# Moving the next pair's key projection behind the second block of scores in a six-stage transformer kernel

### Which function is being tuned?

```python
normed = x * jax.lax.rsqrt(jnp.mean(x * x, axis=-1, keepdims=True) + EPS)
qkv = normed @ W_qkv.T + b_qkv
qkv = qkv.reshape(*qkv.shape[:-1], N_HEADS, D_HEAD, 3)
q, k, v = (qkv[..., 0], qkv[..., 1], qkv[..., 2])
scores = jnp.einsum('bqhd,bkhd->bhqk', q, k)
scores = jnp.where(causal_mask, -jnp.inf, scores)
attn = jax.nn.softmax(scores, axis=-2)
z = jnp.einsum('bhqk,bkhd->bqhd', attn, v)
return z.reshape(*z.shape[:-2], N_HEADS * D_HEAD) @ W_o.T + b_o
```

### What was edited?

TensorE's program for a pair issues the key projection of the next pair after blocks 2 and 3 of the scores, instead of ahead of them. The programs of the other engines, the waits and the banks are the same.

```diff
                     if g >= 2 or not first:
                         output(T, g - 2)
+
+                    scores(T, g, 2, first)
+                    scores(T, g, 3, first)
+
                     if more:
                         project(T, g + 1, 1)
-
-                    scores(T, g, 2, first)
-                    scores(T, g, 3, first)
-
                     if g == 0 and first:
```

### What did one profiled run look like?

One profiled execution on the slowest core, in us unless ns is written; L12 is line 12 of the kernel. 1 busy time (PEld: TensorE's weight loads), 2 busy tenths in 40 slices (PEclk: granted clock), 3 DMA queues, 4 the chain that ended last, 5 costly groups with the idle time before them and its releaser, 6 DMA issues. The chain is left out here.

```text
span 1551.6 us, 23144 instructions
## 1 busy us (share of the span) xinstructions
PE 1367.3 (88%) x6058; PEld 779.7 (50%) x6058; DVE 968.2 (62%) x2990; ACT 792.0 (51%) x2041; POOL 346.1 (22%) x555
## 2 busy tenths in 40 slices
PE   6999999799999999999999699999966767886675
PEld 4555555445545454555544355555534445654443
DVE  4455556366666666666665345555569995658996
ACT  4444445256666666666666344444544443444442
POOL 2111102012111111121111111010136651015663
PEclk9999999899999999999999899999988898988987
DMA  6000000000000000000000000000000000000001
GB/s 182 1 1 1 0 1 1 1 1 1 1 1 1 1 1 2 0 1 1 1 1 1 1 1 1 1 0 1 1 0 1 0 1 1 1 1 1 1 0 55
DMA packets 13209, 10.32 MB, mean 7 GB/s; under 512 B 1640, under 2 KB 11568, under 8 KB 13104
## 3 DMA queue, kind: packets, MB, share of 16 engines
q1 hardware_dynamic: 13104, 9.15, 2.2%
HBM read 7.05 MB, written 2.10 MB: 6 GB/s over the span
## 5 line engine op out<-in xcount | busy, mean ns | idle before, releaser
L1121 ACT ACTIVATE arena<-bank,nmax 128x512 f32<-128x512 f32 (+3 forms) x512 | 264.0, 529 | 194.0 <-DVE nmax L1020 194.0
L1020 DVE CUSTOM_DVE_ANT_0 bank<-bank,mask_kq 128x512 f32<-128x512 f32 (+3 forms) x512 | 236.3, 524 | 190.2 <-PE bank L895 190.2
L538 DVE SCALAR_TENSOR_TENSOR tbuf<-bank,wb 128x512 f32<-128x512 f32 x256 | 176.8, 691 | 237.4 <-PE bank L771 231.8
L778 PE MATMUL bank<-hbuf,downT 128*128 128x512 f32 x512 | 273.6, 617 | 0.0
L681 ACT ACTIVATE hbuf<-tbuf 128x512 f32<-128x512 f32 x256 | 160.8, 628 | 187.6 <-DVE tbuf L538 181.6
L769 PE MATMUL bank<-yT_hi,upT_hi 128*128 128x512 f32 x256 | 187.4, 732 | 0.0
L895 PE MATMUL bank<-q,k 64*128 64x512 f32 (+3 forms) x1024 | 175.6, 461 | 5.6 <-DVE k L1012 3.9
L1178 POOL TENSOR_TENSOR vscaled<-arena,rinv 128x512 f32<-128x512 f32 x64 | 66.7, 1043 | 459.4 <-DVE rinv L1025 459.4
L904 PE MATMUL bank<-arena,vscaled 128*64 128x512 f32 (+3 forms) x1024 | 151.9, 439 | 0.0
L895 PEld LDWEIGHTS bank<-q,k 64*128 64x128 f32 x1024 | 90.3, 188 | 90.1 <-issue 44.2
L1414 PE MATMUL bank<-fdT,arena 128*128 128x128 f32 x384 | 69.4, 325 | 67.1 <-ACT arena L1353 67.1
(11 more groups left out here) (179 smaller groups left out, 2363.9 us busy)
## 6 DMA issues: line engine op xcount, KB each, us to landing
out_dram<-x_res SPq DMA_DIRECT2D x1, 2048.0 KB, 8.7
arena<-in_L_attn_W_qkv_dram SPq DMA_DIRECT2D x3, 512.0 KB, 9.7
arena<-in_L_ffn_w_down_dram SPq DMA_DIRECT2D x1, 1024.0 KB, 8.3
arena<-in_L_attn_W_o_dram SPq DMA_DIRECT2D x1, 512.0 KB, 6.9
x_res<-in_L_attn_x_dram SPq DMA_DIRECT2D x1, 256.0 KB, 2.8
arena<-in_L_ffn_w_down_dram SPq DMA_DIRECT2D x1, 176.0 KB, 3.0
arena<-in_L_ffn_w_gate_dram SPq DMA_DIRECT2D x2, 64.0 KB, 6.1
arena<-in_L_ffn_w_up_dram SPq DMA_DIRECT2D x2, 64.0 KB, 2.4
```

Of the source, the lines that this page charges most:

```text
L538: nc.vector.scalar_tensor_tensor(tbuf[g % 3][:, :], bank[g % 3][:, :], 0.0, wb[g // CPE % 2][:, :], ALU.max, ALU.mult).then_inc(s["t"], 1)
L778: nc.tensor.matmul(bank[3 + n % 2][:, :], downT[:, c, :], hbuf[g % G % 3][:, :], start=c == 0, stop=c == CH - 1)\
L1020: nc.vector.tensor_tensor_reduce(bank[c % 4][:, 0:w], bank[c % 4][:, 0:w], mask_kq[:, 0:w], -1.0, FAR, ALU.add, ALU.min, nmax[g % 2][:, m: ...
L1121: nc.scalar.activation(prob[g % 2][:, h, ROWS[kt]:ROWS[kt + 1]], bank[c % 4][:, 0:S - kt * P], ACT.Exp, scale=-1.0, bias=nmax[g % 2][:, m: ...
```

### How fast was the old version?

| what | value |
|---|---|
| time, median of 3 | 1546.84 us (1546.56 to 1550.07) |
| the profiled execution | 1553.31 us, span 1551.6 us |
| busy PE, DVE, ACT, POOL | 88%, 62%, 51%, 22% |
| first attention's scores | from 289.8 to 857.1 us |

### Faster or slower?

Run time went up by 2.0%.

The kernel with the change took 1578.56 us in the median of 4 runs (1576.32 to 1580.98), against 1546.86 us (1546.56 to 1550.07) before: a ratio of 1.020, with a 95% interval of 1.018 to 1.022, or 31.7 us more.

The account below looks back on a forecast made before the run. A pair's loop of about 8.9 us was bound by TensorE's queue with the chain through VectorE and ScalarE. A net loss of 0.44 to 0.55 us over 63 projections, less 2.8 us, gave about 30 us: 1577 us, range 1566 to 1588.

Parts of the forecast that it names:

- the wait would change its name and not go away: TensorE before the second scores: the 13.5 us wait for the query's bias goes, but it then waits for the second exponential.
- TensorE's queue sets the pair together with the way through VectorE and ScalarE: Steady-state loop per pair of heads: about 8.9 us, set by TensorE's queue and the chain through VectorE and ScalarE.
- The other side: VectorE and ScalarE set the loop, so earlier second scores save two waits, 16.3 us, to about 1530.5 us; chance of faster 0.04.
- The sum: Net loss per pair on TensorE: exposed key projection less the earlier second scores, 0.44 to 0.55 us.
- the earlier start: Second block of scores on TensorE: starts 0.26 us earlier, once the second exponential is over.
- the projection in the open: Key projection on TensorE after the second scores: no longer hidden by the second exponential, costs 0.70 to 0.81 us a pair.
- the wait for the key's bias: TensorE's waits for the key's bias, 2.8 us in all, may go, and are taken off the loss.
- the key's bias would not delay the next pair: Key's bias still comes ahead of the next pair's scores, as the attend matmuls lie between.

### Why was the prediction right?

**The forecast was slower, by about 30 us; the change cost 31.7 us (1546.86 to 1578.56 us).** The cause is lost overlap on TensorE. Before, the next pair's key projection ran while ScalarE was still at the second exponential, for which the second block of scores waits. After, TensorE stands idle there and does the projection later, in the open. One pair took 9.41 us instead of 8.92 with value projections and 8.72 instead of 8.26 without. Over the 62 pairs behind the first the traces differ by 28.7 us, 0.46 us a pair; the other 3 us of the 31.7 were not traced to a place.

**That the wait would change its name and not go away held.** The prediction said that the wait for the query's bias, 13.5 us of matmul idle, would be followed by one for the exponential. The trace after has no more of the former and 47.6 us of waits for exponentials, in 62 of the pairs. In "Perfetto Trace Analysis", section Identifying the Most-Contended Engine, the Trainium skill warns that matmul busy time tells little of the distance to roofline. No run here measured that distance, but the busy share misled in this trace too: TensorE was busy for 101.83 of 105 us before, and still two products of the key projection, 0.46 us of queue, could be left out of a pair for a gain of only 0.20 us.

**That TensorE's queue sets the pair together with the way through VectorE and ScalarE, and not the latter alone, held.** The other side was that second scores which start earlier would shorten the loop, to 1530.5 us. They did start earlier, by 0.26 us a pair, and the pair still grew. With the bias of the query moved behind four exponentials in the changed kernel, the second scores started 3.60 us into a pair instead of 4.19, the pair took 8.14 us instead of 8.72, and the kernel took 1545.69 us, level with before (ratio 0.9984, 0.9966 to 1.0002). So the start of the second scores moves the whole pair. Nothing behind the projection grew: from attend, the multiplication by v, to the next scores the changed kernel took 2.30 us, and before it was 2.31 and 2.57 us. The same move in the kernel before cost 97 us (ratio 1.063), since there the key projection stands ahead of the scores and waits for that bias.

**The sum held for pairs with value projections, with one term left out; for the others it came out by terms that offset each other.** The prediction took 0.26 us for the earlier start (measured 4.44 to 4.18 us, 0.26) and 0.70 to 0.81 us for the projection in the open. It held the queue for 0.81 us, of which the value projection behind it gave back 0.10 (0.89 us before, 0.79 after), so 0.71. It left out that the two second-scores blocks take 0.05 us longer (1.33 instead of 1.28 us), as the last of them now comes up against the fourth exponential: its weights waited 0.40 us. So -0.26 + 0.71 + 0.05 = 0.50, beside the 0.49 measured. In the pair without value projections the scores started only 0.22 us earlier, and the projection held the queue for 0.90 us, more than the forecast's upper end of 0.81, with no value projection behind it to give any back. The end of the wait for the key's bias, for which the forecast had taken off 2.8 us in all, gave 0.27 us back in that one pair: -0.22 + 0.90 + 0.05 - 0.27 = 0.46. That the total came so close to 30 us is in part the luck of these offsets. With two of the three products of the key projection left out, the old order gave back 14 us (ratio 0.9908) and the new one 31 us (1.020 to 0.9997), which shows hidden work against open work directly.

**That the key's bias would not delay the next pair held.** Its 2.8 us of waits between 300 and 850 us went. In the pair without value projections, where the matmuls had sat idle for 0.20 us, attend to the next scores took 445.33 - 442.76 = 2.57 us before and 448.97 - 446.67 = 2.30 after, 0.27 us less.

### What carries over to other kernels?

Before moving work away from a wait, see what the engine would do in its place: a wait is harmless as long as a later one, here for the second exponential, would end after it, and the work between the two is free up to that end. In the kernel before that was 0.67 of the 0.93 us from the start of the key projection to the start of the second scores. Where two engines hand work back and forth in program order, the orders belong together: with all its work, this order of TensorE was level with the old one only once ScalarE's bias stood behind the exponentials, and that ScalarE order with the old TensorE order was the slowest of all.

### What was not expected of the hardware?

With the query's bias moved behind four exponentials in the kernel before, the loss was 97 us, but the pairs at full clock account for only about 85 us. In its trace the granted clock fell in some pairs. Here are windows around one of them, in which TensorE had waits of 1.0 to 1.8 us before 640 us:

```profile
620.00:630.00 10.00, 8.23 (x45) 4.12 (x43) 5.07 (x19) 5.47 (x18) 1.04 (x1) 1.00 0.01 2
630.00:640.00 10.00, 6.95 (x38) 3.16 (x38) 5.59 (x26) 5.37 (x18) 1.98 (x3) 0.96 0.02 5
640.00:650.00 10.00, 10.00 (x40) 4.83 (x40) 3.90 (x14) 3.34 (x11) 2.20 (x6) 0.69 0.00 0
```

A mean of 0.69 over 10 us is a mix of the two levels, 1.2 and 2.4 GHz. In the kernel before, the same windows had 1.00. What such a dip costs shows in two pairs of one kind, both 8.58 us long in the kernel before. One took 11.53 us (479.76 to 491.29) at a granted clock of 0.85, the other 9.96 us (647.30 to 657.26) at 1.00. These are their second scores:

```profile
485.54 2.40 PE L895 MATMUL bank<-q,k 64*128 64x384 f32 x8
...
653.09 1.35 PE L895 MATMUL bank<-q,k 64*128 64x384 f32 x8
```

From the third pair on, ten pairs were some 1.5 us longer than others of their kind, at a granted clock of 0.84 or 0.85, and one took 13.25 us at 0.74. An estimate from these pairs is 15 to 20 us, enough for the rest of the loss; no run held the clock to confirm it. All eleven are among the 33 pairs without value projections, in which TensorE waited 1.5 to 1.8 us for the query's bias. The 28 pairs with them, where it waited 1.05 to 1.09 us, took 10.24 to 10.27 us. The gaps of the change itself, one a pair and at most 1.4 us, left the clock at 1.00 in mid-stage.
